# MLA attention with an FP4 feed-forward on one core: setup and head 0 rearranged, and TensorE multiplying a tile of ones where it would wait

### What does this kernel compute?

```python
# x: (8, 1024, 128); H = 8 heads, D_K = 128, D_C = D_HR = 32
def attention(h, ...):                     # h = layernorm(x)
    c_q, c_kv = h @ W_DQ + b_DQ, h @ W_DKV + b_DKV          # (b, s, 32)
    q_c, k_c, v_c = (per head: c_q @ W_UQ + b_UQ, c_kv @ W_UK + b_UK, c_kv @ W_UV + b_UV)
    q = concat(q_c, c_q @ W_QR + b_QR)                      # (b, 8, s, 160)
    k = concat(k_c, h @ W_KR + b_KR, the same for all heads)
    attn = softmax(q @ k.T / sqrt(160))                     # 1024 x 1024 a head
    return concat_heads(attn @ v_c) @ W_O + b_O

def ffn(x):                                # x = layernorm(x), I = 352
    gate, up = fp4(x) @ fp4(w_gate).T, fp4(x) @ fp4(w_up).T
    return fp4(silu(gate) * up) @ fp4(w_down).T

x = x + attention(layernorm(x))
x = x + ffn(layernorm(x))
```

### Which lines change?

TensorE multiplies `ones` by `ones` into a bank that nobody reads at that time: 40 products before the first transposes, 8 before the first probe, 2 behind most of the odd probes, and 8 in the last round of the tail. `ones` is the first constant written after the two `row_sum_inv` tiles and has a semaphore of its own. The products of W_O (`wvo_products`) and those of the output bias leave the setup for head 0, into `values_ps` and `miscB`, and ScalarE copies them between the exponentials of head 0. W_O is loaded into `xn` after its rows are turned, behind the second load of x. The absorb products of heads 3 to 7 run behind probes 1 and 3 in place of ahead of the first. The shift of head 0 is issued ahead of the rows of key slots 3 and 4, and the projection of key slot 5 moves from step 0 to step 2 of head 0. The values of the first sequence are split after probe 9 in place of probe 11.

```diff
--- before.py
+++ after.py
@@ -119,7 +119,7 @@
 
     FIRST_ORDER = {1: 0, 2: 1, 0: 2}
     FIRST_ALONE = {0: 4, 1: 4, 2: 1}
-    N_SETUP = 8
+    N_SETUP = 10
 
     assert 2 * LAT == P and D == P and DK == P and NT * P == S and H == NT
 
...
@@ -146,6 +146,7 @@
         TAIL_GATE_UP = ((miscB, miscA), (rowmax_ps[0], rowmax_ps[1]))
 
 
+        N_FIRST, N_KEYS, N_PAIR, N_LAST = 40, 8, 2, 8
         ident = sb("ident", [P, P])
         ones = sb("ones", [P, P])
         ones_row = ones[0:1, :]
...
@@ -187,6 +188,7 @@
         rstd = sb("rstd", [P, NT])
         minus_mean = sb("minus_mean", [P, NT])
         xn = sb("xn", [P, NT, D])
+        wo = xn
         xn_t = sb("xn_t", [P, S])
         k_hi2 = sb("k_hi2", [P, S], F32R)
         keys = [sb(f"keys{i}", [P, S], F32R) for i in range(2)]
...
@@ -207,7 +209,6 @@
         shift_rows = sb("shift_rows", [2 * NT, P], F32R)
         prob = sb("prob", [P, 2 * NRING, HALF])
         wuq, wuk, wuv = (prob[0:rows, 2 * k:2 * k + 2, :].rearrange("p r n -> p (r n)") for k, rows in enumerate((W, DC, W)))
-        wo = prob[:, 6:8, :].rearrange("p r (h n) -> p (r h) n", n=D)
         prob_lo = sb("prob_lo", [P, NRING, NSPLIT * P], F16)
 
         prob_hi = prob[:, :, :].bitcast(BF16).rearrange("p r (n two) -> p r n two", two=2)[:, :, :, 1]
...
@@ -374,6 +377,8 @@
 
             if (h, u) in KK_SLOTS and b + 1 < B:
                 return b + 1, KK_SLOTS[h, u]
+            if b == 0 and h == 0:
+                return (0, 5) if u == 2 else None
             return (b, KK_SLOTS_LATE[h, u]) if (h, u) in KK_SLOTS_LATE else None
 
         def lows(b, s):
...
@@ -453,7 +458,6 @@
             load(up_w_loaded, wuk[:, :], W_UK)
             load(up_w_loaded, wuv[0:DC, :], W_UV)
             load(up_w_loaded, wuv[DC:DC + 1, :], row(b_UV))
-            load(up_w_loaded, wo[:, :, :], W_O.rearrange("(h p) n -> p h n", p=P))
 
             sp.dma_start(bo_row[:, :], row(b_O)).then_inc(out_stored[0], 16)
             sp.dma_start(bdkv_row[:, :], row(b_DKV)).then_inc(out_stored[1], 16)
...
@@ -566,6 +570,8 @@
                 sp.dma_start(kk[h][QK - 1:QK, cols(s)].bitcast(F32), lo[at + DC:at + W, :].bitcast(F32)).then_inc(signal, 16)
 
             load_x(1)
+            sp.wait_ge(xn_transposed, 2)
+            sp.dma_start(wo[:, :, :], W_O.rearrange("(h p) n -> p h n", p=P)).then_inc(wo_loaded, 16)
             sp.wait_ge(tiles_cleared, 2 * H)
             load_first(0, 1, first_keys_loaded)
             load_first(0, 2, first_keys_loaded)
...
@@ -575,9 +581,9 @@
             load_first(0, 0, first_rows_loaded)
             for h in range(1, GROUPS[0][1]):
                 load_first(h, 0, kk_loaded[0])
+            load_shift(0, 0, 0)
             load_kk_high(0, 3)
             load_kk_low(0, 3)
-            load_shift(0, 0, 0)
             copy_cq(0, 0)
             load_kk_high(0, 4)
             load_kk_low(0, 4)
...
@@ -738,6 +744,20 @@
                 act.wait_ge(whole_used, NT * (n + 1))
                 nc.scalar.copy(ctx_t[:, :], values_ps[1][:, 0:HALF - SPLIT]).then_inc(ctx_moved, 1)
 
+            def copy_wvo(h):
+
+                if h % 4 == 0:
+                    act.wait_ge(setup_pe, 8 + h // 4)
+                at = h * DC % P
+                ins = nc.scalar.activation(wvo[at:at + DC, h * DC // P, :], values_ps[h // 4][0:DC, h % 4 * P:(h % 4 + 1) * P],
+                                           ACT.Copy, scale=unscale[:, 0:1])
+                if h % 4 == 3:
+                    ins.then_inc(setup_act, 1)
+
+            def copy_bias_out():
+                act.wait_ge(setup_pe, N_SETUP)
+                nc.scalar.copy(bias_out[:, :], miscB[:, 0:D]).then_inc(setup_act, 1)
+
             def exponentials(n, u):
                 tile = key_tile(n, u)
                 if tile >= NRING:
...
@@ -760,6 +780,13 @@
                             above_half(n + ahead, h + ahead, k // 2)
                         if u == 1 and kk_slot(b, h, 0):
                             kk_high(*kk_slot(b, h, 0))
+                        if b == 0 and h == 0 and u in (2, 3):
+                            copy_wvo(2 * u - 4)
+                            copy_wvo(2 * u - 3)
+                        if b == 0 and h == 0 and 5 <= u < 9:
+                            copy_wvo(u - 1)
+                        if b == 0 and h == 0 and u == 10:
+                            copy_bias_out()
                         if u == 3 and in_stage(b, h, 2):
                             copy_xq_t(i - 1, STEADY[2])
                         if u == (3 if h else 5) and in_stage(b, h, 1):
...
@@ -813,16 +840,6 @@
 
                 nc.scalar.mul(absorb[:, 0, first:past, :], src.rearrange("p (h c) -> p h c", c=W), SCALE).then_inc(setup_act, 1)
 
-            def copy_wvo(g, src):
-
-                act.wait_ge(setup_pe, 6 + g)
-                act.wait_ge(scales_ready, 2)
-                for h in range(4 * g, 4 * g + 4):
-                    at = h * DC % P
-                    ins = nc.scalar.activation(wvo[at:at + DC, h * DC // P, :], src[0:DC, h % 4 * P:(h % 4 + 1) * P],
-                                               ACT.Copy, scale=unscale[:, 0:1])
-                ins.then_inc(setup_act, 1)
-
             act.wait_ge(setup_pe, 1)
             copy_turned(scores_ps[0][:, 0:3 * (W + DC)], 0, 3)
             for half in range(2):
...
@@ -837,18 +854,17 @@
             copy_turned(values_ps[1][:, 0:2 * (W + DC)], 6, 2, False)
             nc.scalar.copy(head_t[:, :, W + P:], values_ps[1][:, 2 * (W + DC):2 * (W + DC) + H * W].rearrange("p (h c) -> p h c", h=H))\
               .then_inc(setup_act, 1)
-            act.wait_ge(setup_pe, 5)
-            absorb_high(3, H, values_ps[0][:, 0:(H - 3) * W])
             for k in range(0, PLEAD, 2):
                 above_half(k // NSTEP, k // NSTEP, k % NSTEP // 2)
+                if k == 0:
+                    act.wait_ge(setup_pe, 5)
+                    absorb_high(3, 6, values_ps[0][:, 0:3 * W])
                 if k == 2:
-                    copy_wvo(0, scores_ps[1])
+                    act.wait_ge(setup_pe, 6)
+                    absorb_high(6, H, values_ps[1][:, 0:2 * W])
                 if k == 6:
-                    copy_wvo(1, scores_ps[0])
-                if k == 10:
-                    act.wait_ge(setup_pe, 8)
-                    nc.scalar.copy(bias_out[:, :], values_ps[1][:, 0:D])
-                    nc.scalar.copy(bias_c[:, :], values_ps[1][:, D:D + DC]).then_inc(setup_act, 1)
+                    act.wait_ge(setup_pe, 7)
+                    nc.scalar.copy(bias_c[:, :], values_ps[1][:, 0:DC]).then_inc(setup_act, 1)
                 if k == 14:
                     kk_high(0, 3)
                 if k == NSTEP + 2:
...
@@ -901,7 +917,7 @@
             for half in range(2):
                 nc.vector.memset(row_sum_inv[:, half, :], 1.0).then_inc(values_used[half], 1)
 
-            nc.vector.memset(ones[:, :], 1.0).then_inc(consts_ready, 1)
+            nc.vector.memset(ones[:, :], 1.0).then_inc(ones_ready, 1)
             nc.vector.memset(half_power[:, :], 0.5).then_inc(consts_ready, 1)
             nc.vector.memset(minus_half[:, :], -0.5).then_inc(consts_ready, 1)
             for r in range(2):
...
@@ -1259,14 +1275,18 @@
             absorb_low(0, 3, rowmax_ps[0][:, 0:3 * W])
             kk_low(0, 1)
             kk_low(0, 0)
-            dve.wait_ge(setup_act, 5)
-            absorb_low(3, H, values_ps[0][:, 0:(H - 3) * W])
             for k in range(1, PLEAD, 2):
                 probe_max(k // NSTEP, k // NSTEP, k % NSTEP)
+                if k == 1:
+                    dve.wait_ge(setup_act, 5)
+                    absorb_low(3, 6, values_ps[0][:, 0:3 * W])
+                if k == 3:
+                    dve.wait_ge(setup_act, 6)
+                    absorb_low(6, H, values_ps[1][:, 0:2 * W])
+                if k == 9:
+                    dve.wait_ge(setup_act, 7)
+                    split_values(0, 0, values_ps[0])
                 if k == 11:
-                    dve.wait_ge(setup_act, 8)
-                    split_values(0, 0, values_ps[0])
-                if k == 13:
                     split_halves(0, 0)
                 if k == 15:
                     split_maxima(0, 0)
...
@@ -1535,6 +1555,26 @@
                     else:
                         last = tr(miscB[0:m, t * P:(t + 1) * P], wq_down[:, k:k + m], ident[:, :])
                 last.then_inc(setup_pe, 1)
+
+            def wvo_products(g):
+
+                if g == 0:
+                    pe.wait_ge(c_moved, 1)
+                    pe.wait_ge(wo_loaded, 16)
+                else:
+                    pe.wait_ge(setup_act, 7)
+                for h in range(4 * g, 4 * g + 4):
+                    last = mm(values_ps[g][0:DC, h % 4 * P:(h % 4 + 1) * P], head_t[:, h, W + P:W + P + DC], wo[:, h, :],
+                              start=True, stop=True)
+                last.then_inc(setup_pe, 1)
+
+            def output_bias():
+
+                for r in range(2):
```

(68 more changed lines are left out.)

### What did one profiled run look like?

One profiled execution on the slowest core, in us unless ns is written; L12 is line 12 of the kernel. 1 busy time (PEld: TensorE's weight loads), 2 busy tenths in 40 slices (PEclk: granted clock), 3 DMA queues, 4 the chain that ended last, 5 costly groups with the idle time before them and its releaser, 6 DMA issues.

```text
span 1372.6 us, 33844 instructions
## 1 busy us (share of the span) xinstructions
PE 1282.1 (93%) x11297; PEld 871.4 (63%) x11297; DVE 1128.4 (82%) x2868; ACT 1031.1 (75%) x2210; POOL 1061.9 (77%) x1676
## 2 busy tenths in 40 slices
PE   5899998999999999999999999999999999999856
PEld 3555565667666676667666676667666676666544
DVE  4376766888988988888988988888988988899677
ACT  3388877887878877888778878887878887877521
POOL 4087777888888888888888888888888888999700
PEclk8589999999999999999999999999999999999977
DMA  3210011102111011101111011101110021100000
GB/s 92 60 45 23 18 45 41 32 24 63 44 32 33 22 52 47 37 25 53 47 39 33 12 57 51 37 25 50 47 35 23 6 63 50 37 10 10 22 5 16
DMA packets 58549, 50.19 MB, mean 37 GB/s; under 512 B 15509, under 2 KB 42966, under 8 KB 58376
## 3 DMA queue, kind: packets, MB, share of 16 engines
q1 hardware_dynamic: 58376, 48.03, 12.5%
HBM read 10.04 MB, written 4.19 MB: 10 GB/s over the span
## 4 chain that ended last, share of the span: by engine, by line
PE 67%; DVE 15%; issue 8%; ACT 6%; POOL 2%; SPq 1%; ACTq 0%; POOLq 0%; DMA 0%; DVEq 0%
PE scores_ps L1451 15%; PE rowmax_ps L1434 13%; PE values_ps L1479 8%; PE values_ps L1465 5%; PE values_ps L1467 5%; DVE pair_max L993 4%; PE miscA L1522 3%; ACT above L687 2%; PE miscA L1508 2%; PE miscB L1511 2%; PE miscB L1498 2%; ACT prob L747 2%; PE values_ps L1485 1%; DVE quant L334 1%; PE miscB L1491 1%
## 5 line engine op out<-in xcount | busy, mean ns | idle before, releaser
L628 POOL TENSOR_TENSOR prob_lo<-prob 128x256 f16<-128x256 f32 x1020 | 637.3, 645 | 214.9 <-ACT above L687 211.4
L747 ACT ACTIVATE prob<-scores_ps 128x512 f32<-128x512 f32 x1024 | 612.4, 601 | 186.1 <-PE scores_ps L1451 180.0
L993 DVE CUSTOM_DVE_ANT_0 pair_max<-rowmax_ps,above 128x512 f32<-128x512 f32 x512 | 351.9, 687 | 159.2 <-ACT above L687 152.4
L1451 PE MATMUL scores_ps<-cq,kk 100*128 100x512 f32 x1024 | 403.9, 462 | 20.3 <-ACT prob L747 14.3
L630 POOL TENSOR_TENSOR prob_lo<-prob 128x256 f16<-128x256 f32 x510 | 362.5, 711 | 4.5 <-ACT prob L747 4.5
L687 ACT ACTIVATE above<-rowmax_ps 128x512 f32<-128x512 f32 x512 | 304.1, 594 | 27.9 <-PE rowmax_ps L1434 22.6
L1451 PEld LDWEIGHTS scores_ps<-cq,kk 100*128 100x128 f32 x1024 | 177.3, 192 | 97.7 <-ACT prob L747 52.5
L1434 PE MATMUL rowmax_ps<-kk,cq 98*128 98x512 f32 x512 | 216.3, 422 | 18.1 <-DVE row_max L993 15.9
L1465 PE MATMUL values_ps<-cval,prob 128*128 128x65 f16 x3072 | 222.6, 194 | 3.6 <-DVE prob_lo L1281 2.2
L1465 PEld LDWEIGHTS values_ps<-cval,prob 128*128 128x128 bf16 x3072 | 207.0, 101 | 28.0 <-issue 12.0
L1467 PE MATMUL values_ps<-cval,prob_lo 128*128 128x65 f16 x3072 | 221.3, 194 | 0.0
(11 more groups left out here) (260 smaller groups left out, 1798.9 us busy)
## 6 DMA issues: line engine op xcount, KB each, us to landing
kk<-stage_hi SPq DMA_DIRECT2D x125, 66.0 KB
kk<-stage_hi SPq DMA_DIRECT2D x125, 64.0 KB
kk<-stage_lo SPq DMA_DIRECT2D x125, 64.0 KB
kk_diff<-stage_hi SPq DMA_DIRECT2D x64, 66.0 KB
x_in<-in_L_attn_h_t_dram SPq DMA_DIRECT2D x8, 512.0 KB, 4.4
out_dram<-y SPq DMA_DIRECT2D x64, 64.0 KB
x_res<-in_L_attn_h_t_dram SPq DMA_DIRECT2D x56, 64.0 KB, 1.9
cq<-cq SPq DMA_DIRECT2D x8, 392.0 KB
```

Of the source, the lines that this page charges most:

```text
L628: pool.tensor_tensor(prob_lo[:, r, part], prob[:, r, part], prob_hi[:, r, part], ALU.subtract)
L747: nc.scalar.activation(prob[:, u % 2 * NRING + tile % NRING, :], scores_ps[u % 2][:, :], ACT.Exp).then_inc(prob_ready, 1)
L993: nc.vector.tensor_tensor_reduce(out=pair_max[:, :], in0=rowmax_ps[1][:, :], in1=above[:, j % 2, :], scale=1.0, scalar=LOWEST, op0=ALU.add ...
L1451: mm(to[:, :], kk[h][:, t * P:(t + 1) * P], cq[par][h % 2][:, cols(half)], start=True, stop=True)\
```

### How long did it take before?

| | |
|---|---|
| Median of three runs | 1371.44 us |
| Profiled execution, its own time | 1374.54 us |
| Span of its trace | 1372.6 us |
| Mean granted clock of TensorE | 0.961 |
| TensorE matmuls busy | 1282.1 us, 93% |
| VectorE / ScalarE / GpSimd busy | 1128.4 / 1031.1 / 1061.9 us |
| Chain that ended last: TensorE / VectorE / issue / ScalarE | 67% / 15% / 8% / 6% |
| TensorE busy, 40 slices of 34 us, in tenths | 5899998999999999999999999999999999999856 |
| Granted clock in the same slices | 8589999999999999999999999999999999999977 |

### What did the forecast say?

The prediction took the first 90 us or so, TensorE work then the sync engine's queue ahead of the first score, and the last ten to decide the gain: 7 + 1 + 5 + 7 - 3 = 17 us, giving 1354 us, range 1345 to 1362.

### Did it help?

The edit saved 0.55% of the run time.

| | before | after |
|---|---|---|
| Median of 11 runs each | 1372.09 us (1369.08 to 1374.62) | 1366.03 us (1361.39 to 1369.91) |
| Ratio | | 0.9945, 95% interval 0.9928 to 0.9963 |
| Profiled execution, its own time | 1374.54 us | 1362.54 us |
| Span of its trace, mean granted clock | 1372.6 us, 0.961 | 1360.8 us, 0.976 |
| First score | 66.66 us | 56.89 us |

What follows compares the result with a forecast made beforehand.

Steps and rivals of the forecast that it cites:

- 7 for moved products: Before the first score: output bias products (3.58 us) and W_O products (1.85 us, about twice) leave for head 0, 7 us.
- 1 for absorb products: Before the first score: five heads' absorb products run behind the first probes, which then wait for key rows; 1 us counted.
- 5 for the shift's queue: Sync engine's queue, 56.12 to 64.02 us: shift issued ahead of key slot 3; 5 of 7.9 us counted, maxima must be ready.
- 7 for the clock: TensorE at higher clock: 3 us back from 66.66 to about 80 us, 4 us in setup work between 26 and 50 us.
- minus 3 for head 0: Inside head 0: the moved products cost about 3 us, with nine more ScalarE copies there.
- if the filler of ones keeps the clock up from the start: Condition for the clock's gain: 3 us in the serial stretch from 66.66 us, 4 us in setup between 26 and 50 us.
- a wait that ended at 13.7 us: Start of the kernel: the forty first products fill this wait and should end about then.
- under 1 us was forecast for the last eight products of ones: Tail: eight products run in a wait for VectorE just ahead of the last turns and down products; under 1 us.

Runs made afterwards that it cites:

- the second set: The kernel before, unchanged, in the 23 runs beside the last two follow-up kernels: 1372.17 us.

### Why was the prediction wrong?

The forecast was 17 us less, 1354 us with a range of 1345 to 1362, in the sum 7 for moved products, 1 for absorb products, 5 for the shift's queue, 7 for the clock, minus 3 for head 0. Measured were 6.1 us (1372.09 to 1366.03 us, ratio 0.9945, 0.9928 to 0.9963) and, in a repetition, 11.1 us (1374.95 to 1363.8 us, ratio 0.9924, 0.9898 to 0.9950). The direction was right, the size was not, and 1366.03 us lies above the range.

**The main cause of the gain.** TensorE spent less time at a granted clock of 0.50, half of full speed, and the larger part of that came from the products of ones in the probe stretch, the stretch of the first 24 probe products ahead of the first score. With all products of ones left out, the changed kernel took 1370.03 us, beside 1363.8 us for the full change and 1374.95 us for the kernel before: 6.2 us for the products of ones (an estimated interval from the single times is 1 to 10 us), 4.9 us for the moved work. With only the first forty and the last eight kept it took 1370.65 us beside 1372.17 us for the kernel before, 1.5 us less (ratio 0.9981, 0.9959 to 1.0004). So the forty and the eight add nothing that can be seen, and the moved work is worth between some 1.5 and 5 us. Low-clock time, 2 x (1 - mean granted clock) x span, was 106 us a run before (101 us in the second set), 95 us without products of ones, 96 us with the forty and the eight alone, and 74 us with all. In the first 100 us of the traces the mean granted clock was 0.76 before, 0.80 without them, 0.78 with the forty and the eight alone, and 0.88 in both traces of the full change, which is 48, 40, 44 and 24 us of low-clock time. Whether the eight products ahead of the first probe or the pairs behind the later ones do it was not run apart.

Over the 141 runs whose clock is on record, a microsecond of low-clock time went with 0.36 us of run time. By that line the 32 us less of it account for the whole gain of the full change, and the 11 us less without products of ones for 4 of its 5 us. So the moved work and the clock are not separate gains by this line; that the moves save by leaving less work in a stretch at half clock is argued from it, not shown by a run.

**The step that failed: "if the filler of ones keeps the clock up from the start".** It did not, and nothing tried here did. The forecast took it that TensorE at work from the start would hold the clock through the setup. With TensorE multiplying from 1.1 us on in place of 12.3 us, the clock fell in the slice from 20 to 25 us (mean 0.79 there), and the forty products put alone into the kernel before left its time within the noise: 1373.92 us beside 1374.95 us, ratio 0.9992 (0.9970 to 1.0013). With eighteen more products shortly ahead of the fall it came at 25.1 us all the same, and the kernel took 1370.12 us beside 1372.17 us before (ratio 0.9982), less of a gain than the full change without them (0.9924 and 0.9945). From 20 to 60 us the mean granted clock was 0.65 before and 0.70 and 0.74 in the two traces of the changed kernel, not 1.00. One piece of that stretch, the value projection, moved the wrong way: 1.71 us before, 3.55 us after. The forty products do shorten the first steps: the first key projection took 1.12 us in place of 2.07 us, and some 1.4 us were saved by the next step, where TensorE then waited 0.86 us for the last weights. The forecast let them fill a wait that ended at 13.7 us; the first transposes started at 12.29 us before, and at 12.38 us behind the forty products.

In size the forecast's 7 us for the clock and the 6.2 us measured for the products of ones lie close, and that is luck: the gain came from the probe stretch (0.85 from 45 to 55 us in the repeated run, 0.50 without products of ones), not from a clock kept up from the start.

**The terms that were too large: what the moves are worth.** Without the clock the forecast was 7 + 1 + 5 - 3 = 10 us, and the moves alone gave 4.9 us or less. In the trace without products of ones the first score came 6.8 us earlier (59.86 against 66.66 us), where 13 us were forecast, and head 0 took 3.3 us longer, where 3 were. What was too large are the terms of the shift and of the absorb products, told below.

The Trainium skill, "TensorE: Matmul & The Clock Gate", Part 1, says that the default is throttled and that activity releases the throttle. The trace agrees with it for the first forty products (the halved key projection) and for those of the probe stretch (0.85 against 0.50 at 45 to 55 us). It does not agree at 20 to 25 us, where TensorE was busy 5.00 of 5 us in the changed kernel and the clock fell. The measurement decides: being busy did not hold the clock there. What made it fall stays open. Turns and products of 33 columns stand just ahead of the fall; with full-width products put among the turns it fell all the same, inside those products, but the small products between the two groups of turns stayed as they were.

**The shift's queue: mis-sized.** The forecast took 5 us out of 7.9 us of queue ahead of the transfer of head 0's shift. TensorE waited only 3.6 us for the shift, as its own last probes and a key projection ended 3.6 us before the first score; that wait bounds the gain, whatever the queue does. With the shift alone issued first in the kernel before, the wait ahead of the first score was still 1.6 us: a second wait, for VectorE to read the last key projection out of its bank, had been hidden behind the one for the shift. So 2.0 us of it went, and the rest goes only because the full change moves that second wait into head 0 too; the kernel took 1373.7 us beside 1374.95 us, ratio 0.9979 (0.9956 to 1.0002).

**The absorb products: the forecast gave them 1 us of gain, and the rows give a loss.** These are the products that fold the up projections of heads 3 to 7, moved behind the first probes. Taken from the trace without products of ones against the one before, the way from the end of the key projections to the first probe became 3.4 us shorter (8.5 to 5.1 us, of which 3.0 us is now a wait on the first key rows), but the five heads' products, 5.7 us at half clock before, now stand between the probes, where TensorE has no room for them at that clock. By these rows the move costs some 2 us. That it costs this much was argued from the traces; it was not run alone.

**Head 0: forecast to come out even.** The forecast set 3 us from the clock against 3 us of moved work. ScalarE's busy time in head 0 grew from 13.08 to 16.38 us, and head 0 took 18.83 us at a mean clock of 0.64 before and 19.63 us at 1.00 after (21.56 us at 0.92 in the repeated run, 22.16 us at 0.87 without products of ones). So head 0 grew by 0.8 to 3.3 us in spite of the higher clock. That the copies moved onto ScalarE and the moved products cause this is argued from these rows; it was not run alone.

**The tail: under 1 us was forecast for the last eight products of ones.** From the start of the last turns to the last product it took 4.49 us without the eight products, 2.84 and 3.49 us with them in two traces of the changed kernel, and 4.51 us in the kernel with only the first forty and the last eight. So the last steps ran at full clock behind them in one trace (0.99 from 1355 us on) and at half clock in another (0.50).

**What stays open.** The two measurements of the changed kernel, 6.1 and 11.1 us less than before, are two separate sets of runs and their intervals overlap; which is nearer was not settled. The kernel before itself had medians of 1372.09, 1374.95 and 1372.17 us in three sets. The share of the first forty and of the last eight within the changed kernel lies under the scatter, and of the moves only the shift's place was run alone.

### What carries over to other kernels?

Before pricing a clock gain, look at whether a stretch at full busy time still has a low granted clock: there the filler of idle time has nothing to fill, and it was no cure here. Products of ones paid in the probe stretch (6 us here), where TensorE waited on a transfer and then on other engines step by step, and the eight ahead of the first probe did not delay it (31.55 us with them, 31.53 us without). Added to a stretch that is busy already, eighteen of them moved the work that follows by 5.6 us (the projection of the first keys from 23.68 to 29.23 us). A queue ahead of a wait is worth at most the wait that the engine shows, not the length of the queue, and work moved out of a setup has to be priced on the engine that copies its result in the new place.

### What did the runs show of the hardware?

- The mean granted clock of TensorE varies from run to run of one kernel, and the time goes with it: 0.953 to 0.969 and 1383.06 to 1367.55 us for the kernel before. The slope over 141 runs of all kernels was 0.36 us per us at half clock. The Trainium skill, "TensorE: Matmul & The Clock Gate", in its table of terms, gives the penalty as about the throttled time x (1 - K/N), which is 0.5 for half clock; the measured slope is lower. Part of the low-clock time here lies in the tail, where VectorE is the busier engine: from 1320 to 1330 us before, at a granted clock of 0.50, VectorE was busy 8.33 of 10 us and TensorE 5.81.
- In all eight traces the first fall of the clock came between 22.9 and 25.5 us, whether TensorE had started at 1.1 or at 12.3 us, and whether it was busy 3.33 or 5.00 of the 5 us from 20 to 25 us: the means of the slice from 20 to 25 us were 0.79 to 1.00, those of the next slice 0.50 to 0.55.
- The profile shows 1.00 ahead of the first fall in all kernels, but one product of 512 columns took 2.07 us at 15 us in the kernel before and 1.12 us behind forty products of ones: at the start of a trace the duration tells the clock, the granted clock of the profile does not.
